# Splitting the last stage: a mixer loop that sorts tokens by expert, and an expert loop over sorted tiles

## The diff under test

The third stage becomes two loops. The mixer loop has three steps of lag: groups s (output projection and RMS norm), s - 1 (MLP and layer-norm statistics) and s - 2 (modulated input of the feed-forward, router score on VectorE, position in sorted order). The gate `ga` is folded into l3 and into the residual. A token with a positive score goes to the front of a DRAM table, the others to its back, counted by five small bf16 matmuls; each row is 386 floats: feed-forward input, residual, gate `gb`, token number and mark. Four indirect DMAs a group, issued by GpSimd, scatter the rows. The expert loop then takes 17 tiles of 512 sorted rows through the shared chunks and one expert's chunks (8 chunks); the expert's weights are copied to a fixed place by VectorE at each tile. The tile in which one expert's tokens end and the other's begin is taken twice, once with each, so there are 17 tiles; rows of the wrong expert go to spare rows behind the output. Finished rows are scattered back to token order by four indirect DMAs a tile. The layout of some weights, the modulation rows and the loads follow; the semaphores of the Toeplitz loads are merged (six front blocks share one, eight middle blocks another). The old step goes whole; its lines are left out of the diff.

```diff
+        def mixer(engine, step):
+            for s in range(4):
+                step(s, s % 2)
+            with engine.Fori(2, NG // 2) as h:
+                step(h * 2, 0, True)
+                step(h * 2 + 1, 1, True)
+            for s in range(NG, NG + 2):
+                step(s, s % 2)
+        def experts(engine, step):
+            step(0, False, True)
+            with engine.Fori(1, STEPS - 1) as t:
+                step(t, True, True)
+            step(STEPS - 1, True, False)
...
+            def sorted_tile(t):
+                at = sp.value_load(tile_at[0:1, ds(t, 1)], min_val=0, max_val=TOK - GT)
+                return sorted_dram.ap()[ds(at, GT), :].rearrange("(j p) r -> p j r", p=P)
+            def load_h2(t):
+                src = sorted_tile(t)
+                wait(sp, "trX", t)
+                sp.dma_start(h2_in[:, :].rearrange("p (j c) -> p j c", c=P), src[:, :, 0:P]).then_inc(S["h2_in"], 16)
+            def load_rest(t):
+                src = sorted_tile(t)
+                wait(sp, "out_s", t)
+                wait(sp, "dst_s", t)
+                sp.dma_start(rest_in[:, :].rearrange("p (j r) -> p j r", r=ROW - P), src[:, :, P:]).then_inc(S["rest_in"], 16)
...
+                if has(s, 2, loop):
+                    act.wait_ge(S["nmr_s"], s - 1)
+                    wait(act, "h2_s", s - 2)
                     for j in range(TILES):
...
+                        i = act.activation(cent[:, j * P:(j + 1) * P], row_part(rows[odd], ROW, X1, X1 + P)[:, j, :], ACT.Identity,
+                                           scale=rstd[:, j:j + 1], bias=nmr[:, j:j + 1])
+                    i.then_inc(S["xhat_s"], 1)
...
+                if has(s, 0, loop):
+                    hold(act, "y2_s", s + 1)
+                    for j in range(TILES):
+                        i = act.activation(junk2[:, j * P:(j + 1) * P], tok(s, j), ACT.Square, accum_out=sumsq[:, j:j + 1])
                     i.then_inc(S["sumsq2"], 1)
...
+                if has(s, 1, loop):
+                    gelu(1)
+                    gelu(2)
+                if has(s, 0, loop):
+                    hold(act, "rms2", s + 1)
                     for j in range(TILES):
...
+                        i = act.activation(znorm[:, j * P:(j + 1) * P], tok(s, j), ACT.Copy, scale=rms[:, j:j + 1])
                     i.then_inc(S["znorm_s"], 1)
...
+            def part(t, prev, more):
+                def hidden(k):
+                    bias = W("up_b")[:, k:k + 1] if k < HC else extra_now[:, k - HC:k - HC + 1]
+                    if k in DVE_RELU:
+                        act.wait_ge(S["hid_dve"], t * len(DVE_RELU) + DVE_RELU.index(k) + 1)
+                        act.activation(ring(hid_hi, k), ring(hid, k), ACT.Copy).then_inc(S["hid_hi_s"], 1)
+                        return
+                    if k == HC:
+                        act.wait_ge(S["pick_down"], t + 1)
+                    act.wait_ge(S["ffn_mm"], t * CHUNKS + k + 1)
+                    if prev or k >= RING:
+                        act.wait_ge(S["down_mm"], t * CHUNKS + k - RING + 1)
+                    act.activation(ring(hid, k), UB[k % 4][:, :], ACT.Relu, bias=bias)
+                    act.activation(ring(hid_hi, k), UB[k % 4][:, :], ACT.Relu, bias=bias).then_inc(S["hid_hi_s"], 1)
+                hidden(0)
+                if prev:
+                    result(t - 1)
+                for k in range(1, CHUNKS - 1):
+                    hidden(k)
+                if more:
+                    high_of_input(t + 1)
+                hidden(CHUNKS - 1)
+            def result(t):
+                act.wait_ge(S["down_mm"], (t + 1) * CHUNKS)
+                act.wait_ge(S["pick_down"], t + 1)
+                act.activation(ffoT[:, :], bank[3][:, :], ACT.Identity, bias=extra_now[:, HC:HC + 1]).then_inc(S["ffoT_s"], 1)
...
+            def step(s, odd, loop=False):
+                if has(s, 0, loop):
+                    dve.wait_ge(yx2_in[odd], loaded(s, odd, 32))
+                    wait(dve, "outp", s)
+                    dve.tensor_tensor(yx[:, :], y_now[odd][:, :], x2_now[odd][:, :], ALU.mult).then_inc(S["yx_s"], 1)
+                if has(s, 2, loop):
+                    dve.wait_ge(S["xhat_s"], s - 1)
+                    dve.tensor_tensor(tiles(cent[:, :]), tiles(cent[:, :]), per_sequence(mod3[odd], 1, 3), ALU.mult).then_inc(S["h2a_s"], 1)
+                def gated(n):
+                    dve.wait_ge(S["up_mm"], (s - 1) * LB + 2 * n + 2)
+                    dve.wait_ge(S["gelu_s"], (s - 1) * FFC + n + 1)
+                    m = mlp[:, n * GT:(n + 1) * GT]
+                    dve.tensor_tensor(m, UB[(2 * n + 1) % 4][0:FW, :], m, ALU.mult).then_inc(S["mlp_s"], 1)
+                if has(s, 1, loop):
+                    gated(0)
+                if has(s, 0, loop):
                     dve.wait_ge(S["outp"], s + 1)
...
+                    dve.tensor_tensor(group(s), bank[2][:, :], group(s), ALU.add).then_inc(S["y2_s"], 1)
+                if has(s, 2, loop):
+                    h2 = row_part(rows[odd], ROW, 0, P)
+                    h2_4 = h2.rearrange("p (b q) c -> p b q c", b=SEQ)
+                    dve.wait_ge(S["h2a_s"], s - 1)
+                    dve.tensor_tensor(h2_4, tiles(cent[:, :]), per_sequence(mod3[odd], 2, 3), ALU.add).then_inc(S["h2_s"], 1)
+                if has(s, 1, loop):
+                    gated(1)
+                if has(s, 2, loop):
+                    dve.wait_ge(S["h2_s"], s - 1)
+                    p3 = product[:, :].rearrange("p (j c) -> p j c", c=P)
+                    dve.tensor_tensor(p3, h2, gate_row[:, :].rearrange("p (o c) -> p o c", o=1).to_broadcast([P, TILES, P]), ALU.mult).then_inc(S["prod_s"], 1)
+                    dve.wait_ge(S["prod_s"], s - 1)
+                    dve.reduce_sum(score[:, :], p3, axis=mybir.AxisListType.X).then_inc(S["score_s"], 1)
+                if has(s, 1, loop):
+                    gated(2)
+                if has(s, 2, loop):
+                    e = marks[:, TILES:2 * TILES]
+                    dve.wait_ge(S["score_s"], s - 1)
+                    dve.tensor_scalar(e, score[:, :], 0.0, None, ALU.is_gt).then_inc(S["marks_s"], 1)
+                    dve.tensor_scalar(row_part(rows[odd], ROW, MARK, MARK + 1)[:, :, 0], score[:, :], 0.0, None, ALU.is_gt)
+                    hold(dve, "marks_s", s - 1)
+                    dve.scalar_tensor_tensor(back[:, :], e, 0.0, from_end[:, ds((s - 2) * TILES, TILES)], ALU.is_equal, ALU.mult).then_inc(S["back_s"], 1)
+                if has(s, 1, loop):
+                    x1 = row_part(rows[1 - odd], ROW, X1, X1 + P)
+                    if has(s, 3, loop):
+                        for j in range(TILES):
+                            dve.wait_ge(sorted_out[j], 16 * (s - 2))
+                    dve.wait_ge(S["xg_s"], s)
+                    def half_of(b):
+                        js = slice(b * SQT, (b + 1) * SQT)
+                        dve.wait_ge(S["l3_mm"], (s - 1) * SEQ + b + 1)
+                        dve.tensor_tensor(x1[:, js, :], L3B[b][:, :].rearrange("p (j c) -> p j c", c=P)[:, js, :],
+                                          xg[:, :].rearrange("p (j c) -> p j c", c=P)[:, js, :], ALU.add).then_inc(S["x1_s"], 1)
+                        dve.wait_ge(S["x1_s"], (s - 1) * SEQ + b + 1)
+                        for j in range(b * SQT, (b + 1) * SQT):
+                            i = dve.bn_stats(stats[:, 6 * j:6 * j + 6], x1[:, j, :])
+                        return i
+                    half_of(0)
+                if has(s, 2, loop):
+                    dve.wait_ge(S["pre_s"], s - 1)
+                    dve.wait_ge(S["back_s"], s - 1)
+                    wait(dve, "base_s", s - 2)
+                    dve.scalar_tensor_tensor(pos[odd][:, :], bank[3][:, 0:TILES], base[odd][:, :], back[:, :], ALU.add, ALU.add).then_inc(S["pos_s"], 1)
+                    dve.tensor_tensor(base[1 - odd][:, :], bank[3][:, TILES:TILES + 1], base[odd][:, :], ALU.add).then_inc(S["base_s"], 1)
+                if has(s, 0, loop):
                     dve.wait_ge(S["zT_hi"], s + 1)
...
+                    low_part(zT, "zT_lo")
+                if has(s, 1, loop):
+                    half_of(1).then_inc(S["bn2"], 1)
+                    hold(dve, "bn2", s)
+                    for j in range(TILES):
+                        i = dve.bn_aggr(mv[:, 2 * j:2 * j + 2], stats[:, 6 * j:6 * j + 6])
+                    i.then_inc(S["mvar2"], 1)
+                    dve.wait_ge(S["mvar2"], s)
+                    dve.tensor_scalar(negm[:, :], mv[:, :].rearrange("p (j k) -> p j k", k=2)[:, :, 0], -1.0, None, ALU.mult).then_inc(S["negm_s"], 1)
...
+            def pick(t, of, done):
+                at = block_at(1) + of * hidden
+                here = slice(of * hidden, (of + 1) * hidden)
+                e = dve.value_load(other[0:1, ds(t, 1)], min_val=0, max_val=1)
+                if of:
```

(195 more changed lines are left out.)

630 lines of the change are left out of this document (258 added, 372 removed).

## What the kernel has to compute

```python
h = _layernorm(x) * (1 + ca) + sa                       # mod = silu(c) @ wmod, per sequence
...                                                     # in_proj, short conv, long conv, gate x2
y = y @ out_proj_w.T + u
zm = rmsnorm(y, post_norm_w)
mlp = gelu(zm @ l1_w.T) * (zm @ l2_w.T) @ l3_w.T        # 128 -> 336 -> 128
x = x + ga * (y + mlp)
h = _layernorm(x) * (1 + cb) + sb
gate_scores = h @ gate_w.T                              # 2 experts
top1 = argmax(softmax(gate_scores))
one_hot = jax.nn.one_hot(top1, 2)
masked = h[None] * one_hot.T[:, :, None]
hid = relu(einsum('end,edh->enh', masked, w1) + b1)     # 128 -> 512, both experts on every token
expert_out = einsum('enh,ehd->end', hid, w2) + b2
shared = relu(h @ sw1 + sb1) @ sw2 + sb2                # 128 -> 512 -> 128
x = x + gb * (expert_out.sum(axis=0) + shared)
```

## The kernel as it stood

| what | value |
|---|---|
| time, median of 3 runs | 652.96 us (652.83 to 653.53) |
| the profiled execution, its time / its span | 651.84 us / 650.0 us |
| PE busy | 591.7 us (91%) |
| DVE busy | 507.9 us (78%) |
| ACT busy | 396.5 us (61%) |
| POOL busy | 231.7 us (36%) |
| mean granted TensorE clock | 0.976 of full |
| DMA | 60.54 MB, mean 93 GB/s |
| chain that ended last, by engine | PE 81%, DMA 6%, DVE 5%, ACT 3% |

### Its profile

The page is one execution under the profiler, slowest core; times in us unless marked ns, Lnnn a source line. Parts: engine busy times, 40 slices in busy tenths (PEclk is TensorE's granted clock), DMA queues, the critical chain, the costliest instruction groups (busy, mean ns, idle before and its releaser), DMA issues.

```text
span 650.0 us, 11171 instructions
## 1 busy us (share of the span) xinstructions
PE 591.7 (91%) x3062; PEld 423.7 (65%) x3062; DVE 507.9 (78%) x1079; ACT 396.5 (61%) x913; POOL 231.7 (36%) x249
## 2 busy tenths in 40 slices
PE   1499999989255999999999999999999999999997
PEld 0244454447144777777877778777777877778775
DVE  4888888621325898988889898898988889898884
ACT  5378778751231675756656665575756657665565
POOL 1445545410220434414245241434414245241430
PEclk9999999999657999999999999999999999999999
DMA  7866777629612012031110202112031111202001
GB/s 182 251 197 224 233 222 218 231 70 304 227 46 74 0 42 66 24 89 48 41 58 30 67 30 80 48 40 65 24 89 48 41 55 34 67 29 82 16 0 32
DMA packets 57184, 60.54 MB, mean 93 GB/s; under 512 B 2560, under 2 KB 48464, under 8 KB 57040
## 3 DMA queue, kind: packets, MB, share of 16 engines
q1 hardware_dynamic: 52784, 54.05, 27.5%
q10 hardware_dynamic: 4384, 6.29, 2.8%
HBM read 47.47 MB, written 12.86 MB: 93 GB/s over the span
## 4 chain that ended last, share of the span: by engine, by line
PE 81%; DMA 6%; DVE 5%; ACT 3%; issue 3%; POOL 1%; SPq 0%; ACTq 0%; DVEq 0%; POOLq 0%
PE bank L993 32%; PE bank L1011 20%; PE bank L924 11%; PE bank L1063 6%; PE bank L914 6%; DMA convolved<-stage 3%; PE bank L1028 2%; PE bank L947 2%; DVE hid_lo L346 1%; PE bank L971 1%; DMA modulation<-xv 1%; DMA mod<-modulation 1%; DVE hid L732 1%; DMA toep_front<-wmod 1%; DVE res L670 0%
## 5 line engine op out<-in xcount | busy, mean ns | idle before, releaser
L346 DVE TENSOR_TENSOR hid_lo<-hid,hid_hi 128x512 fp32r<-128x512 f32 x176 | 150.3, 861 | 26.0 <-ACT hid_hi L527 23.8
L526 ACT ACTIVATE hid<-bank,w_sb 128x512 f32<-128x512 f32 x112 | 76.9, 686 | 77.4 <-PE bank L993 71.5
L924 PE MATMUL bank<-hT,win_taps 128*128 128x512 f32 (+2 forms) x192 | 88.5, 597 | 0.0
L993 PE MATMUL bank<-h2T_hi,w_hi 128*128 128x512 f32 x208 | 86.1, 414 | 1.6 <-DVE h2T_lo L735 1.5
L993 PE MATMUL bank<-h2T_lo,w_hi 128*128 128x512 f32 x208 | 82.6, 397 | 0.0
L993 PE MATMUL bank<-h2T_hi,w_lo 128*128 128x512 f32 x208 | 82.6, 397 | 0.0
L1011 PE MATMUL bank<-hid_hi,w_down_hi 128*128 128x512 f32 x192 | 80.3, 418 | 0.9 <-DVE hid_lo L346 0.3
L828 POOL TENSOR_SCALAR rstd<-mv 128x4 f32<-128x4 f32 x32 | 7.2, 225 | 202.4 <-DVE mv L684 202.4
L527 ACT ACTIVATE hid_hi<-bank,w_sb 128x512 fp32r<-128x512 f32 x112 | 76.4, 682 | 0.0
L1011 PE MATMUL bank<-hid_lo,w_down_hi 128*128 128x512 f32 x192 | 75.4, 393 | 0.0
L1011 PE MATMUL bank<-hid_hi,w_down_lo 128*128 128x512 f32 x192 | 75.0, 391 | 0.0
(11 more groups left out here) (117 smaller groups left out, 1176.5 us busy)
## 6 DMA issues: line engine op xcount, KB each, us to landing
toep_middle<-filter SPq DMA_DIRECT2D x8, 1024.0 KB, 6.7
toep_front<-filter SPq DMA_DIRECT2D x6, 1024.0 KB, 6.9
mod<-modulation SPq DMA_DIRECT2D x16, 384.0 KB, 3.5
mod<-modulation SPq DMA_DIRECT2D x16, 256.0 KB, 4.2
gate_rows<-stage ACTq DMA_DIRECT2D x16, 256.0 KB, 4.0
convolved<-stage SPq DMA_DIRECT2D x16, 256.0 KB, 5.4
xin<-x SPq DMA_DIRECT2D x16, 256.0 KB, 2.8
x_now<-gate_rows SPq DMA_DIRECT2D x16, 256.0 KB, 3.3
```

The costliest lines, as they stand in the source:

```text
L346: engine.tensor_tensor(ring(hid_lo, k), ring(hid, k), ring(hid_hi, k).bitcast(F32), ALU.subtract).then_inc(S["lo_pool" if k in LO_POOL els ...
L526: act.activation(ring(hid, k), UB[q % 4][:, :], ACT.Relu, bias=bias)
L924: i = pe.matmul(by_sequence(dst[:, :])[:, :, lag:], win_taps[:, at:at + P], by_sequence(h[:, :])[:, :, 0:length - lag], start=lag == 0, st ...
L993: i = pe.matmul(dst, w[:, column:column + width], x[:, :], start=first, stop=last)
```

## Expected

The prediction took TensorE to bound the old loop; the two new loops, 487 us against 446, cost 41 us more and the ends about 15, so 653 + 56 = 709; it predicted 706 us, range 655 to 748.

## Timing with the edit

The kernel now needs 35.1% more time.

The changed kernel takes 881.8 us (median of 4 runs, 880.58 to 882.8) against 652.89 us: 1.351 times as long, 95% interval 1.3485 to 1.3542, so 229 us slower. The profiled execution after has a span of 880.3 us.

What follows compares the result with a forecast made beforehand.

Steps and rivals of the forecast that it cites:

- That TensorE bounds the kernel: Where the change acts, TensorE was taken as the limit: busy 48.41 of 48.50 us in two steady groups.
- dropping eight of 24 triples: Eight of 24 three-matmul chunk products leave each group: 5.6 us; with other TensorE changes some 75 us over sixteen groups.
- what mixer and feed-forward did for each other goes: In the split loops, waits of one are no longer covered by matmuls of the other; no separate size given.
- the lengths of the two new loops: Mixer and expert loops together 487 us against 446 for the old loop, so 41 us longer.
- A mixer step: Mixer loop: 15 us a group, 240 in all, from VectorE work, a handoff and slowing by scatters.
- some 11 us of VectorE passes: Mixer loop: about ten 128x512 passes at 0.7 to 0.85 us plus an estimated 3.5 us, near 11 us.
- 3 us for the way from the mean over GpSimd and ScalarE back to VectorE: End of mixer step: power on GpSimd, four ScalarE scalings, before VectorE passes its next first pass; 3 us.
- let the scatters only slow the passes: Mixer loop: GpSimd's four scatters a group slow VectorE's long passes; no separate size given.
- A tile: Expert loop: VectorE's work plus 3 to 5 us of its waiting make 14.5 us, times 17, 247 us.
- Filling, draining and the last scatter: Around the expert loop: draining scatters, loading the first sorted tile, filling and last scatter add about 15 us.
- the 56 us that were forecast: Whole kernel: the loss added to 653 us to give 709, from 41 us of loops and about 15 of ends.

## Looking back

### Why the prediction was wrong in size and right in direction

**The main cause.** Before, mixer and feed-forward of neighbouring groups shared one loop, and the mixer's chain over four engines was nearly as long as the loop. With the whole feed-forward left out the old kernel still took 637.6 us beside 653.5, so the feed-forward cost 16 us there. A group took 28.4 us without it and 27.95 with it; only behind the last group, where the feed-forward stands alone, does it show (from the last y * x2 to the end 33.6 us instead of 52.7). Part of this is the clock: the mixer alone ran at 0.67 of full clock, and at full clock its chain is an estimated 24 us, from what the same products took at the upper level. The change takes this almost free work out and gives it a loop of its own: 356.8 us. What it gets back is a shorter mixer, 345.8 us instead of the 472.0 of the whole old stage; presumably the three steps of lag cut its chain, which no run tests. 345.8 + 356.8 - 472.0 = 231, and that is the loss.

**That TensorE bounds the kernel, and that dropping eight of 24 triples is worth 5.6 us a group on it, was wrong.** This was read from a busy time of 48.41 in 48.50 us; the sum that gave the forecast doesn't use it, for it sets the old loop as measured against estimates of the two new ones. With exactly these triples left out of the old loop the kernel took 659.5 us. With TensorE's resulting wait filled by matmuls that nobody reads, so that the clock stayed at 0.98, a group took 27.46 us instead of 27.95: 0.5 of 5.6 us. A full TensorE and the chain through the mixer had nearly the same length, and the profile showed only the first. The Trainium skill, "Perfetto Trace Analysis", section "Identifying the Most-Contended Engine", says that matmul busy time is no good measure of how near a kernel is to its limit and names the share of peak FLOPs and weight-load time instead. The traces agree in part: weight loads filled 77% of the old loop and 67% of the one with a third less feed-forward (72% with its wait filled), which leaves more room than 99.8% suggests, but none of these numbers shows the chain.

**That what mixer and feed-forward did for each other goes was right,** and stronger than said. The same page of the Trainium skill, section "Optimization Strategy", says that performance may be improved by interleaving regimes in which different engines are the most contended. The old kernel did so, and the runs agree: a group takes 28 us with or without the feed-forward.

**The steps that failed are the lengths of the two new loops.** A mixer step was put at 15 us and took 20.4. The forecast added some 11 us of VectorE passes and 3 us for the way from the mean over GpSimd and ScalarE back to VectorE, and let the scatters only slow the passes. VectorE's work was less than that, 9.7 us in a round of 20.5. What the forecast put at nothing stands between its passes: the products with l3 and the counts before them, for which the next sum on VectorE waits, take 6.0 us of the round, and ScalarE's squares and gelu 1.9. And the scatters are part of the ring: the root for the next step stands behind them in GpSimd's order and starts 2.6 to 2.9 us after the mean is ready. With plain stores from another queue in their place the step took 18.4 us and the kernel 848 us. With the root moved ahead of them they delayed the root of the RMS norm instead, and the kernel took 896 us. The forecast also had all matmuls at the upper level; the granted clock was 0.76 and half of the l3 products took 2.85 us, not 1.35. TensorE had waited 3.65 us before them.

A tile was put at 14.5 us and took 20.5. The forecast followed VectorE and overlooked SyncE's order. The load of the next input stood behind a load that waits for the previous output; 3.9 us of transfer, with register loads before it and slow matmuls behind it, fell into every tile. With the two loads swapped a tile took 17.1 us and the kernel 828 us. Of the tile that is left, 2.6 us more than estimated, no run took the parts apart. With matmuls that nobody reads in TensorE's waits, and so a clock of 1.00, a tile of the changed kernel took 18.5 us.

Filling, draining and the last scatter were put at 15 us and cost about 3. The ends take 345.8 - 16 x 20.4 + 356.8 - 17 x 20.5 = 28 us, against 472.0 - 16 x 27.88 = 26 before: the short first steps of the mixer loop pay for most of what was expected.

The sum: 16 x 5.4 + 17 x 6.0 - 12 = 176 us, which is what lies between the 56 us that were forecast and the 231 that were lost. The forecast's own sum gives 709 us; it names 706 without a reason.

The load's place (53 us), the scatters (34) and the low clock (33, measured with TensorE's waits filled) come to 120 us of the 229 if neither takes from the others nor adds to them; no run had all three. The rest, some 109 us, is put down to the overlap given up: that is argued from the runs of the old kernel, and no run of the changed kernel gave the overlap back.

### What to carry to other kernels

An engine that is 99.8% busy need not be the only limit: a chain of handoffs of the same length can hide below it. Before work is moved to save that engine's time, leave the work out and time the loop; here that would have shown that a third of the feed-forward was worth nothing. When two stages with opposite needs share a loop, splitting them costs the sum of two rings, so follow each new ring through every engine's program order, the queue that issues the loads and the one that issues the scatters included.

### What the runs showed of the hardware

- An indirect DMA of 128 rows takes GpSimd 0.96 to 1.35 us, with 0.30 us before the next, whether the row has 386 floats or 128 (medians 965 and 962 ns), and lands 2.8 or 2.3 us after issue. The Trainium skill, "DMA: Bandwidth & Descriptors", section "Anatomy of one DMA — SWDGE (gpsimd) path", gives about 2.0 us plus bytes / 436e3 for a DMA issued by GpSimd and names no indirect one; an estimate by it is 2.45 us for the long rows and 2.15 for the short ones, and the landings, 2.8 and 2.3, lie a little above.
- An address taken from a table in SBUF is not free: in the views of one tile SyncE spent 0.27 us on the load of it and 0.15 us on register work, VectorE 0.31 us and 0.19 us; between the end of the output and the issue of the next input lay 1.4 us of SyncE's queue, 0.38 of it the issue of the other load.
- The same twelve l3 products took 2.85 us after waits of 3.65 us. With the waits cut to 1.9 to 2.2 us by filling they took 2.5 to 2.9 us in most steps, and 2.2, 2.1 and 1.6 us in three, after waits of the same length. In the expert loop sixteen filling matmuls before the wait held the clock at 1.00.
